# Sorting edges by 64 lanes and half tiles, and single-chunk waits of the gathers, in a two-layer graph kernel

### What is the reference?

```python
# 50000 nodes of 64 features, 100000 edges sorted by dst:
# 25000 random pairs in both directions, and one loop for each node
def conv(x, W1, W2, src, dst, n):
    deg_out = clip(segment_sum(1, src, n), 1.0)
    deg_in  = clip(segment_sum(1, dst, n), 1.0)
    norm = rsqrt(deg_out[src] * deg_in[dst])
    msg = (x[src] @ W1 + x[src] * x[dst] @ W2) * norm[:, None]
    return x @ W1 + segment_sum(msg, dst, n)

h = relu(conv(x, W1_1, W2_1, src, dst, 50000))
h = conv(h, W1_2, W2_2, src, dst, 50000)
out = layernorm(x + h)
```

### What does the change do?

One-hots have 64 lanes for 128, and columns stand for half tiles. The window is 8 columns for 5, each frame's bank holds 128 columns, edges are ordered so that those of one group lie side by side, and a window that runs over the frame's end puts its last columns into the next frame's bank with a second matmul. The lanes 64 to 127 of each one-hot buffer are cleared once by GpSimd. `add` goes: ScalarE (`take`) copies each finished bank to the grid and the node numbers, with one copy for each half of the partitions. Five loads of x, for 220 tiles and not 308, stand ahead of the sort's scratch. In both layers TensorE signals `summed` for each chunk and not for each batch, and each gather waits for the chunk that held its place before; in layer one this was a wait for the scaling of the whole batch.

```diff
-WIN = 5
+HALF = P // 2
+WIN = 8
+SLOT_BACK = 1
+NODE_BACK = 4
 BACK = 0
-NODE_BACK = 2
-AREA = 7
...
+
+
+PIECES = [(k, r, 56) for k in range(6) for r in (0, 56)] + [(6, 0, 32), (6, 32, 32), (7, 0, 32), (8, 0, 16)]
+LANE_CUTS = {56: (0, 21, 42, HALF), 32: (0, 32, HALF), 16: (0, HALF)}
+WHOLE_PIECES = 2
 LAST_PIECE = [max(i for i, p in enumerate(PIECES) if p[0] == k) for k in range(FRAMES)]
...
-X_FIRST = 308
-X_LOADS = [(a, a + 44) for a in range(0, X_FIRST, 44)] + [(a, a + 41) for a in range(X_FIRST, FULL_TILES, 41)]
+X_FIRST = 220
+X_LOADS = [(a, a + 44) for a in range(0, X_FIRST, 44)] + [(a, min(a + 43, FULL_TILES)) for a in range(X_FIRST, FULL_TILES, 43)]
...
+            for h in hot:
+                G.memset(h[:, HALF:P, :], 0.0).then_inc(idle_lanes, 1)
...
-                nc.tensor.matmul(frame(f), nil[:, 0:P], nil[:, :].rearrange("p (a c) -> p a c", a=4), start=True, stop=False, skip_group_check=True)
+                    pe.wait_ge(slots_taken, f - 6)
+                    pe.wait_ge(nodes_taken, f - 6)
+                nc.tensor.matmul(bank[FRAME_BANK[f]][:, :], nil[:, 0:P], nil[:, :], start=True, stop=False, skip_group_check=True)
 
             def place(i):
-                f, b0, nb = PIECES[i]
+                f, r0, n = PIECES[i]
+                if i == 0:
+                    clear(0)
+                if i == LAST_PIECE[f] and f + 1 < FRAMES:
+                    clear(f + 1)
                 if i == 0 or PIECES[i - 1][0] != f:
-                    clear(f)
                     pe.wait_ge(spread_made, f + 1)
+                if i < 3:
+                    pe.wait_ge(idle_lanes, i + 1)
                 pe.wait_ge(hots_made, i + 1)
-                n = FRAME_PS[f]
-                for b in range(b0, b0 + nb):
-                    for p in range(n):
-                        w0 = 4 * p + b // 2
-                        last = nc.tensor.matmul(frame(f)[:, :, w0:w0 + WIN], hot[i % 3][:, :, (b - b0) * n + p], spread[f % 2][:, :, :, b * n + p],
-                                                start=False, stop=i == LAST_PIECE[f] and b == b0 + nb - 1 and p == n - 1, skip_group_check=True)
+                width = EB * FRAME_PS[f] if f + 1 < FRAMES else SPAN
+                for r in range(r0, r0 + n):
+                    w = min(WIN, width - r)
+                    last = nc.tensor.matmul(frame(f)[:, :, r:r + w], hot[i % 3][:, :, r - r0], spread[:, f % 2, :, 0:w, r],
+                                            start=False, stop=True, skip_group_check=True)
+                    if w < WIN:
+                        last = nc.tensor.matmul(frame(f + 1)[:, :, 0:WIN - w], hot[i % 3][:, :, r - r0], spread[:, f % 2, :, w:WIN, r],
+                                                start=False, stop=True, skip_group_check=True)
                 last.then_inc(piece_placed, 1)
 
...
+            def take(f):
+
+                act.wait_ge(piece_placed, LAST_PIECE[f] + 1)
+                t, n = FRAME_TILE[f], 4 * FRAME_PS[f]
+                end = FRAME_TILE[f + 1] if f + 1 < FRAMES else CHUNKS
+                for h in range(2):
+                    a, b = max(t - h, 0), end - h if f + 1 < FRAMES else end
+                    col = SLOT_BACK + 2 * (a - t) + h
+                    last = A(k.grid[h * HALF:(h + 1) * HALF, :, BACK + a:BACK + b], frame(f)[0:HALF, 0:3, col:col + 2 * (b - a) - 1:2], ACT.Copy)
+                last.then_inc(slots_taken, 1)
+                back = NODE_BACK // 2
+                a, b = max(t - back, 0), FRAME_TILE[f + 1] - back if f + 1 < FRAMES else TILES
+                for h in range(2):
+                    col = 2 * (a - t + back) + h
+                    last = A(k.number16[h * HALF:(h + 1) * HALF, 1 + a:1 + b], frame(f)[0:HALF, 3, col:col + 2 * (b - a) - 1:2], ACT.Copy)
+                last.then_inc(nodes_taken, 1)
+            for f in range(FRAMES):
+                take(f)
+                if f == 0:
+                    act.wait_ge(slots_taken, 1)
                     A(lane16[:, :], k.grid[:, 1, BACK:BACK + 8 * EARLY], ACT.Copy).then_inc(lanes_read, 1)
+                if f in NORM_FRAMES:
...
                 if i >= 3:
                     dve.wait_ge(piece_placed, i - 2)
-                w = FRAME_PS[f]
-                cuts = LANE_CUTS[nb * w] if i >= WHOLE_PIECES else (0, P)
+                cuts = LANE_CUTS[n] if i >= WHOLE_PIECES else (0, HALF)
                 for l0, l1 in zip(cuts, cuts[1:]):
-                    shape = [P, l1 - l0, nb, w]
-                    last = V.tensor_tensor(hot[i % 3][:, l0:l1, 0:nb * w].rearrange("q l (b p) -> q l b p", b=nb),
-                                           lanes[:, l0:l1, 0:w].unsqueeze(2).to_broadcast(shape),
-                                           by_raw(lane_t, f, b0, nb).unsqueeze(1).to_broadcast(shape), ALU.is_equal)
+                    shape = [P, l1 - l0, n // EB, EB]
+                    last = V.tensor_tensor(hot[i % 3][:, l0:l1, 0:n].rearrange("q l (p b) -> q l p b", b=EB),
+                                           k.lanes8[:, l0:l1, :].unsqueeze(2).to_broadcast(shape),
+                                           raws(lane_t, f, r, n).rearrange("q (p b) -> q p b", b=EB).unsqueeze(1).to_broadcast(shape), ALU.is_equal)
                 last.then_inc(hots_made, 1)
 
...
-                shape = [P, WIN, EB, w]
-                wide = lambda a: a[:, :, 0:EB * w].rearrange("q w (b p) -> q w b p", b=EB)
-                rel = by_raw(rel_t, f).unsqueeze(1).to_broadcast(shape)
+                w = EB * FRAME_PS[f]
+                shape = [P, WIN, FRAME_PS[f], EB]
+                rel = raws(rel_t, f).rearrange("q (p b) -> q p b", b=EB).unsqueeze(1).to_broadcast(shape)
+                near = lambda a: a[:, :, 0:w].rearrange("q w (p b) -> q w p b", b=EB)
                 if f:
                     dve.wait_ge(spread_made, f)
-                V.tensor_tensor(wide(near_s), rel, win_s[:, FRAME_SHIFT[f]:FRAME_SHIFT[f] + WIN, 0:w].unsqueeze(2).to_broadcast(shape), ALU.is_equal)
-                step(V.tensor_tensor(wide(near_n), rel, win_n[:, :, 0:w].unsqueeze(2).to_broadcast(shape), ALU.is_equal))
+                V.tensor_tensor(near(near_s), rel, win_s[:, :, :].unsqueeze(2).to_broadcast(shape), ALU.is_equal)
+                step(V.tensor_tensor(near(near_n), rel, win_n[:, :, :].unsqueeze(2).to_broadcast(shape), ALU.is_equal))
                 if f >= 2:
                     dve.wait_ge(piece_placed, LAST_PIECE[f - 2] + 1)
                 for a in range(4):
-                    last = V.tensor_tensor(wide(spread[f % 2][:, a]), wide((near_s, near_n)[a == 3]), by_raw(value_t[a], f).unsqueeze(1).to_broadcast(shape), ALU.mult)
+                    last = V.tensor_tensor(spread[:, f % 2, a, :, 0:w], (near_s, near_n)[a == 3][:, :, 0:w],
+                                           raws(value_t[a], f).unsqueeze(1).to_broadcast([P, WIN, w]), ALU.mult)
                 last.then_inc(spread_made, 1)
-
-            def add(f):
-                dve.wait_ge(piece_placed, LAST_PIECE[f] + 1)
-                t = FRAME_TILE[f]
-                m = 4 * FRAME_PS[f] + WIN - 1
-                s = k.grid[:, :, t + FRAME_SHIFT[f]:t + FRAME_SHIFT[f] + m]
-                V.tensor_tensor(s, s, frame(f)[:, 0:3, 0:m], ALU.add)
-                V.tensor_tensor(node_grid[:, t:t + m], node_grid[:, t:t + m], frame(f)[:, 3, 0:m], ALU.add).then_inc(added, 1)
-                dve.wait_ge(added, f + 1)
 
             def degrees(i):
...
             spreads(0)
             hots(1)
             for f in range(1, 6):
                 spreads(f)
-                if f - 1 not in EARLY_FRAMES:
-                    hots(2 * f)
-                add(f - 1)
                 if f - 1 in EARLY_FRAMES:
                     a, b = EARLY_FRAMES[f - 1]
-                    early_rows(8 * a, 8 * b)
-                    hots(2 * f)
+                    early_rows(f - 1, 8 * a, 8 * b)
+                hots(2 * f)
+                if f - 2 in NORM_FRAMES:
+                    norms(NORM_FRAMES.index(f - 2))
                 hots(2 * f + 1)
                 if f - 1 in NORM_FRAMES:
                     degrees(NORM_FRAMES.index(f - 1))
-                if f - 2 in NORM_FRAMES:
-                    norms(NORM_FRAMES.index(f - 2))
...
             for b in range((BEGUN, 0)[l], BATCHES):
-                done(pool, rows_scaled if l == 0 else summed, b - RING + 1)
                 for i in range(BATCH[b]):
                     c = FIRST[b] + i
+                    if b >= RING:
+                        pool.wait_ge(summed, FIRST[b - RING] + i + 1)
                     nc.gpsimd.indirect_dma_start(out=rows[:, b % RING, i], out_offset=None, in_=tables[l],
...
+                    last.then_inc(summed, 1)
                     if b in LOOKUPS and i < 3:
                         meet(LOOKUPS[b], 5 + i)
 
...
-                dve.wait_ge(summed, ENDS[g] + 1)
+                dve.wait_ge(summed, FIRST[ENDS[g] + 1])
```

(130 more changed lines are left out.)

2 lines of the change are left out of this document (removed).

### What does the profiler show before the change?

One profiled execution on the slowest core, in us unless ns is written; L12 is line 12 of the kernel. 1 busy time (PEld: TensorE's weight loads), 2 busy tenths in 40 slices (PEclk: granted clock), 3 DMA queues, 4 the chain that ended last, 5 costly groups with the idle time before them and its releaser, 6 DMA issues. The chain is left out here.

```text
span 1131.7 us, 33701 instructions
## 1 busy us (share of the span) xinstructions
PE 820.1 (72%) x13104; PEld 752.0 (66%) x13104; DVE 991.8 (88%) x2403; ACT 734.9 (65%) x2733; POOL 820.5 (72%) x811
## 2 busy tenths in 40 slices
PE   1666577888888887777783667777777776886775
PEld 0565356787788877677773566666677676776765
DVE  8999887999999998786774569989999999998997
ACT  2200335889898898766772357677767677767774
POOL 7377677777777777777764777777777777777771
PEclk9999976998999889988676788989999899899997
DMA  9985412222222222222233233444434433444333
GB/s 209 196 234 222 158 27 50 67 77 72 71 77 67 80 68 67 68 67 53 68 64 96 49 83 77 97 94 105 94 87 94 94 87 85 94 96 94 79 82 66
DMA packets 148546, 105.07 MB, mean 93 GB/s; under 512 B 115752, under 2 KB 128744, under 8 KB 147820
## 3 DMA queue, kind: packets, MB, share of 16 engines
q1 hardware_dynamic: 123032, 71.17, 23.0%
q0 software_dynamic: 25216, 32.50, 14.0%
q10 hardware_dynamic: 212, 0.42, 0.1%
HBM read 58.92 MB, written 45.11 MB: 92 GB/s over the span
## 5 line engine op out<-in xcount | busy, mean ns | idle before, releaser
L826 POOL DMA_INDIRECT c_rows<-table,k_row_i x394 | 382.7, 971 | 136.0 <-issue 119.8
L826 POOL DMA_INDIRECT k_rows<-table,k_row_i x346 | 354.6, 1025 | 114.3 <-issue 104.8
L885 PEld LDWEIGHTS c_out<-k_wcat,c_uvt 128*128 128x128 f32 x1516 | 204.3, 214 | 88.2 <-ACT c_uvt L967 55.3
L885 PE MATMUL c_out<-k_wcat,c_uvt 128*128 128x64 f32 x1516 | 209.8, 298 | 72.8 <-ACT c_uvt L967 70.5
L958 ACT ACTIVATE c_sum<-c_sum,k_xh 128x64 f32<-128x64 f32 x762 | 163.8, 307 | 147.7 <-DVE c_sum L1177 144.6
L1118 DVE TENSOR_SCALAR c_sel<-k_place,k_grid 128x512 bf16<-128x512 f16 (+1 forms) x788 | 244.5, 378 | 0.0
L859 PE MATMUL c_sum<-c_rows,c_sel 128*128 128x64 bf16 x4701 | 169.1, 202 | 47.8 <-DVE c_rows L1128 46.5
L859 PEld LDWEIGHTS c_sum<-c_rows,c_sel 128*128 128x128 bf16 x4701 | 165.8, 104 | 51.7 <-issue 50.4
L945 ACT ACTIVATE c_own<-k_xh 128x64 f32<-128x64 f32 x762 | 195.2, 387 | 0.0
L859 PE MATMUL c_sum<-c_yr,c_sel 128*128 128x64 bf16 x1567 | 181.4, 207 | 1.9 <-DVE c_lo L1148 1.7
L859 PE MATMUL c_sum<-c_rest,c_sel 128*128 128x64 bf16 x1567 | 180.4, 208 | 0.0
(11 more groups left out here) (209 smaller groups left out, 1201.6 us busy)
## 6 DMA issues: line engine op xcount, KB each, us to landing
table<-c_y SPq DMA_DIRECT2D x47, 384.0 KB
out<-c_y SPq DMA_DIRECT2D x47, 256.0 KB, 2.6
c_res<-in_x SPq DMA_DIRECT2D x46, 256.0 KB
c_rows<-table,k_row_i POOLq DMA_INDIRECT x394
k_rows<-table,k_row_i POOLq DMA_INDIRECT x346
table<-k_xh SPq DMA_DIRECT2D x1, 3640.0 KB
table<-k_xh SPq DMA_DIRECT2D x2, 1820.0 KB
table<-k_xh SPq DMA_DIRECT2D x1, 3575.0 KB
```

The lines of the kernel that those rows point to most:

```text
L826: nc.gpsimd.indirect_dma_start(out=rows[:, b % RING, i], out_offset=None, in_=tables[l], in_offset=bass.IndirectOffsetOnAxis(ap=k.row_i[:, ...
L885: last = nc.tensor.matmul(out_bank(g)[:, n, :], uvt[:, g % 2, n, :], weights, start=True, stop=True)
```

### What were the times without the change?

| | before |
| --- | --- |
| median of 3 runs, us | 1136.38 |
| profiled execution, its own time, us | 1133.96 |
| its span, us | 1131.7 |
| VectorE busy | 991.8 us (88%) |
| GpSimd busy | 820.5 us (72%) |
| TensorE matmul busy | 820.1 us (72%) |
| ScalarE busy | 734.9 us (65%) |
| table gathers, layer one and two | 346 and 394 |

### What was expected?

GpSimd's gathers were taken to bound both layers. Batch 13 was put at 200.3 + 4 - 17.5 = 186.8 against 200.4, leaving 13.6 us; rounded to 13, 1136.4 - 13 gave about 1123.5 us, range 1117 to 1130.

### Faster or slower?

The kernel needs nearly the same time, 0.46% more.

The change made the kernel slower: 1142.62 us for 1137.83 us, medians of 16 runs each, a ratio of 1.0046 with a 95% interval of 1.0034 to 1.0059. A later pair of measurements, on a chip where the kernel before took 1129.81 us, gave 1.0063 (1.0036 to 1.0090). The forecast was 1123.5 us.

A forecast was written before the change was run, and what follows sets the result against it.

The forecast's parts named there:

- The step that failed: Head of the sort: GpSimd's early gathers can't start sooner, since they wait for the first frame as before, at 44.7.
- its sum: VectorE in the sort: one-hots save 26 us, wider spreads add some 7, dropped adds give back 4; about 24 us less.
- The frames: Sort frames: a piece's one-hots fall from three operations of 1.41 us to about 2.0 us in all; spreads cost more.
- an end 17 to 18 us earlier: End of the sort, from VectorE's sum of about 24 us less, with TensorE now mattering and scalar copies in the tail.
- The early gathers: GpSimd's 48 gathers before the table, 1.27 us each, should end near 111 instead of 119.8 with shorter one-hot operations.
- its gathers start 14 to 15 us sooner: Layer one: the table should have landed by the early gathers' end, so table gathers start 14 to 15 us earlier.
- The single-chunk waits: Both layers: batch 13 waits for chunk 40's sum, layer two gains nothing, and a gather with a wait costs no more.
- "about 4 us" after scaling: Layer one, batch 13: waiting for chunk 40 to be summed instead of scaled comes about 4 us later.
- The route to a slower kernel: VectorE loses its fast rate on runs of eight, one-hots save nothing, wider spreads double: about 1152 us; slower 0.03.

The follow-up runs named there:

- both undone: The changed kernel with contiguous writes in the copies and the subtraction, and with the batch waits of before: 1118.44 us, ratio 0.9894 to the kernel before.

### Why was the prediction wrong?

**The main cause.** The forecast was 1123.5 us, faster by 1.1%, and the kernel became slower. The sort's new order of edges made ScalarE write the five transposed arrays in single 2-byte elements 16 bytes apart. A copy of 784 elements took a mean of 3.80 us for 0.82 us, 4.8 ns an element for 1.0. All five stand ahead of the first spread (the edges' values laid over a window of columns, which TensorE needs for its first matmul of the sort). They moved it by 13.3 us, and a later start of ScalarE's conversions by 1.5 us more, from 32.75 to 47.59 us; the first frame's row numbers, for which GpSimd's first gathers wait, came 17.0 us later. The same walk in the old kernel, with nothing else, cost 14.7 us (1.0134); the new kernel with contiguous writes and strided reads was faster than the old one, at a ratio of 0.9913 instead of 1.0046 for the whole change. On the first measurements' scale 0.9913 is some 1128 us, inside the stated range of 1117 to 1130. The Trainium skill, in its page SBUF — State Buffer, section "Door 1: The DMA port swizzle", says that each access that crosses to a new 16-byte line pays a penalty. By that rule the slow copies are what one would expect, and the trace agrees for writes; it gives no price.

**The step that failed.** The prediction held that GpSimd's early gathers "wait for the first frame as before, at 44.7", and its sum counted one-hots, spreads and adds only, and nothing for the copies ahead of them. The diff printed above leaves their line out; in the kernel it is `A(edge_order(COPIES[a]), ...)`, where `edge_order` makes the output step by 8 elements. The gathers began at 61.70, so 17.0 us of head were missing from the sum: 13.3 for the copies, 1.5 for the later conversions, and 2.2 between first spread and row numbers, for wider spreads, TensorE's longer placing and clearing, and ScalarE's copies out of the bank. The last two remain with contiguous writes: there the gathers began at 48.34, 3.7 us later than held.

**The frames.** The sort works through nine frames of edges, a large one in two pieces of 56 rows. That half lanes and dropped adds outweigh wider windows was right. The one-hots of a piece took three operations of 0.77 us, 2.2 us in all, where 2.0 was said, and spreads took 0.63 us for 0.45. From the first frame's row numbers to the last, the sort took 14.6 us less. The forecast of an end 17 to 18 us earlier was too much, though: with contiguous writes and the old waits the last row numbers were made at 109.45 for 119.99, 10.5 us earlier. 4.0 us of what was missing lie in the head, where the first frame's row numbers came at 47.54 for 43.56. The rest is in the frames: VectorE no longer bounds them by itself; it waits for TensorE before the degrees, as its timeline after shows:

```profile
75.25 0.28 DVE L507 TENSOR_SCALAR k_deg<-a_bank 128x110 f16<-128x110 f32 x1 [2.74 <-PE a_bank L327]
...
94.61 0.28 DVE L507 TENSOR_SCALAR k_deg<-a_bank 128x112 f16<-128x112 f32 x1 [2.13 <-PE a_bank L327]
```

Between these two marks two frames pass, 9.7 us each; before, the same marks stood at 62.13 and 85.39, 11.6 us each. The forecast's terms had about 3 us saved in a large frame (2 in each of two pieces of one-hots, less 1 for the wider windows), and the traces show 1.9. The wait of 2.13 us, 1.1 us a frame, is the difference.

**The early gathers.** Once begun, the 48 gathers straight from x ran as forecast: 64.2 us, where about 66 was said and 75.1 was measured before. A gather took a mean of 1.04 us for 1.27. All three traces with the old sort show 75.0 to 75.1 us and all five with the new one 64.2 to 65.2, so the new sort does it; that it is the shorter one-hot operations is read from this and was not isolated. That the table would have landed by their end, so that its gathers start 14 to 15 us sooner, was wrong: with contiguous writes GpSimd still waited 3.51 us for it, and they started 9.2 us sooner.

**The single-chunk waits.** That they give layer two nothing, and that a gather with a wait costs no more (0.94 us, 0.30 after the one before), was right. In layer one the rows of batch 12 take the place of batch 4's, and those of batch 13 that of batch 5's; a gather used to wait until the old rows were scaled, and now waits until they are summed. The price of this was expected at batch 13 and "about 4 us" after scaling. It fell on batch 12, and there TensorE first does five degree lookups (L859) and a group's 16 matmuls (L902) before it sums (L877). The timelines of VectorE, which scales batch 4 (L1157), and of TensorE after:

```profile
188.07 0.69 DVE L1157 TENSOR_TENSOR c_yr<-k_rows 128x512 f32<-128x512 f32 x1
...
187.09 0.33 PE L859 MATMUL k_p_count<-k_deg,c_hot_t 128*128 128x392 f16 x1
...
191.89 0.48 PE L859 MATMUL k_p_count<-k_deg,c_hot_t 128*128 128x392 f16 x1 [0.81 <-DVE c_picks L1111]
192.17 3.51 PE L902 MATMUL c_out<-k_wcat,c_uvt 128*128 128x64 f32 x16
195.47 0.26 PE L877 MATMUL c_sum<-c_yr,c_sel 128*128 128x64 bf16 x1
```

Batch 4 is scaled from 188.07, its first chunk is summed by about 196.3, and the 97th gather, the first of batch 12, starts at 196.59, 8.5 us after the scaling began. In the old kernel the waits alone moved the 105th gather, the first of batch 13, by 3.6 us and the median by 1.8 us (1.0016, within its interval of none); taking them out of the kernel with contiguous writes gained 2.4 us (0.9894 for 0.9913). So the place and the length of the wait were wrong, but its price at the 105th gather was no more than the 4 us that the sum allowed, and this isn't what made the forecast fail.

**The route to a slower kernel** that was named, VectorE losing its fast rate on runs of eight elements, didn't come: 3,584 elements of one-hots took 2.02 us, 0.56 ns each, and 7,168 took 3.89 us, 0.54 ns each, before. The slow writes that count were on another engine and in another operation.

**What stays open.** The new sort alone measured 1.0003 and the waits alone 1.0016, and the whole 1.0046 and 1.0063. About 3 to 5 us of the whole are in neither part. The whole wasn't timed beside its parts, on the chip that they shared. Another pair of runs does close the sum: the new kernel with contiguous writes, 0.9913, times the slow copies alone in the old kernel, 1.0134, is 1.0046. By it the new sort alone is what is out of line, for the kernel with both undone, 0.9894, times 1.0134 is 1.0027, above that run's interval (0.9988 to 1.0019). No run decides this. In the traces the stretch from the 105th to the last gather of layer one differs by up to 6.1 us, which is large enough to hide it; whether the execution, the chip or the waits set it isn't shown.

### What carries over to other kernels?

When a diff changes the order of a tile, cost every operation that writes it again, the small copies that feed the stage too, and look on which side the step lies: let the writes run contiguously and the reads step. Look for what stands in series ahead of the first unit of a pipelined stage; nearly 3 us on each of five copies there undid all that the faster frames had gained. And before a wait is moved to a later event of another engine, read what that engine does between the two events, for here it was five lookups and a group's matmuls.

### What did the runs show of the hardware?

ScalarE copied 784 16-bit elements from PSUM in 0.82 us whether it read them in order or in steps of 98 elements, so long as it wrote them contiguously. Written 16 bytes apart, and read in order, they took 3.6 to 3.8 us. VectorE's subtraction of the same shape took 0.56 us with all operands in order, 1.49 us with both sources stepped, and 3.63 us with its output stepped.

A small mask operation on VectorE took 3.25 us for 0.69. The timelines of GpSimd and VectorE after:

```profile
15.24 9.13 POOL L251 MEMSET a_hot<- 128x3584 f16 x3
...
21.68 3.25 DVE L470 TENSOR_SCALAR a_hot<-a_spread 98x1024 int32<-98x1024 int32 x1
```

It is the first of the masks behind `ints_made`, and it ends at 24.93, just after GpSimd's clearing of the idle lanes ends at 24.37. The operations before it, with two sources, ran through the first two clearings at their old lengths. The mask's extra time is 2.6 us, of which 1.5 remain in the start of ScalarE's conversions, since the mask itself began 1.1 us sooner than before. The fifth mask took 1.51 us for 0.68, beside two more GpSimd operations, which ran from 26.42 to 28.90. The Trainium skill, in SBUF — State Buffer, section "SBUF: two separate sides", says that a GpSimd operation and a VectorE operation of a two-port mode exclude each other for a whole instruction; the trace agrees, but no run took the clearing away, so this is read from the times and not shown by an experiment.
